# A state-space block and a routed feed-forward block on one core: both residual sums move to TensorE, with new orders of the head, the last step and the end

## The diff under test

- The residual of the first block, x scaled by its root, is written by ScalarE (new piece c1_xs) and added into the bank of `y @ W_out` by a matmul with the identity that opens the sum. The moments and the norm of that sum (c1_rr, c1_n) read PSUM.
- The residual of the second block, xf, is added into the bank of `h @ W2` by a matmul with the identity. The moments and the norm (c2_zstats, c2_n3) read PSUM.
- The banks of the pieces are listed by hand. A mask's bank is free once ScalarE has copied it.
- Some pieces move within a step. In the last step the masks of chunk 5 come sooner, its W2 matmuls go behind the last unit, and GpSimd does fewer mask multiplies in that step; gamma and beta of chunks 4 and 5 go from GpSimd to VectorE. The pieces of the end have a new order and new banks.
- In the head the diagonal matrices are built before the first dx instead of in unit 3, the first norm comes ahead of the second chunk's moments, and the matmuls of ld are split, with ld and wx ahead of zx2.

```diff
             "pe": [   (PLAN)
-                ["zx2", "zx3", "mask_1"],
-                ["a_tr", "mask_2"],
-                ["wx"],
-                [],
+                ["zx2", "zx3"],
+                ["mask_1"],
+                ["wx", "mask_2"],
+                ["a_tr"],
...
         HEAD = {
-            "pe": """a_tr@0 out_and_x zx0a@0 zx0b@0 zx1a@0 zx1b@0 zx2@0 first_ld wx@0 first_b:0 first_b:1 zx3@0 a_tr@1""",
-            "act": """winT:0 first_norm a_xT@0 a_norm@1 first_silu:0 ...
-            "dve": """a_stats@0 taps a_stats@1 first_norm winT:1 winT:2 x_copies negated sel out_copy first_dx first_coef""",
+            "pe": """a_tr@0 out_and_x zx0a@0 zx0b@0 zx1a@0 zx1b@0 first_ld:0 first_ld:1 wx@0 zx2@0 first_b:0 first_b:1 zx3@0 a_tr@1""",
+            "act": """first_norm winT:0 a_xT@0 a_norm@1 first_silu:0 ...
+            "dve": """a_stats@0 taps first_norm a_stats@1 winT:1 winT:2 x_copies negated sel out_copy diags first_dx:0 first_coef
+                first_dx:1""",
...
         LAST = {
             "pe": [...
-                   "w1_1@5 c2_ohT@5", "w1_2@5", "w2a@4", "w2b@4", "c1_tr@6 mask_0@5", "mask_1@5 mask_2@5", "skip@7", "w2a@5",
-                   "w2b@5"],
+                   "w1_1@5 c2_ohT@5", "w1_2@5", "mask_0@5", "mask_1@5 mask_2@5", "c1_tr@6 w2a@4", "w2b@4", "skip@7", "",
+                   ""],
             "pool": [...
-                     "c2_rs@4 hm_0@5 hm_1@5", "hm_2@5", "c2_gb@4", ""],
+                     "hm_0@5", "c2_rs@4", "", ""],
...
         TAIL = {
-            "pe": """mix:0 o1:0 w22:0 y14 score:0 y15 w01:0 wout:0 wout:1 ohT:0 m01:0 m2:0 w2:0 tr:0 tr:1 mix:1 mix:2
-                mix:3 o1:1 o1:2 o1:3 score:1 w22:1 w01:1 ohT:1 w01:2 w01:3 m2:1 m01:1 score:2 score:3 w2:1 ohT:2
-                ohT:3 w22:2 m01:2 w22:3 m2:2 m2:3 m01:3 w2:2 w2:3""".split(),
+            "pe": """y14 y15 mix:0 wout:0 wout:1 w2a@5 w2b@5 o1:0 w01:0 w22:0 score:0 tr:0 ohT:0 mix:1 m2:0 m01:0 tr:1
+                w01:1 w22:1 o1:1 w2:0 score:1 mix:2 mix:3 ohT:1 o1:2 o1:3 m2:1 m01:1 score:2 score:3
+                w2:1 ohT:2 w22:2 w22:3 m2:2 m01:2 ohT:3 w01:2 w01:3 m2:3 m01:3 w2:2 w2:3""".split(),
-            "dve": """c2_zstats@5 c2_gstats@4 gate:0 gate:1 oh:0 rr:0 rr:1 hm2:0 x1:0 hm01:0 x1:1 c2_gstats@5 z:0 g:0 oh:1
-                out:0 ...
+            "dve": """c2_gb@4 c2_gstats@4 gate:0 gate:1 rr:0 rr:1 x1:0 x1:1 oh:0 c2_zstats@5 hm2:0 hm01:0 c2_gb@5 z:0 oh:1
+                c2_gstats@5 ...
-            "pool": """c2_rs@5 c2_grs@4 r1:0 c2_out@4 r1:1 c2_gb@5 ...
+            "pool": """hm_1@5 c2_grs@4 hm_2@5 c2_out@4 r1:0 r1:1 ...
...
+            def c1_xs(n, par):
+                act.wait_ge(s[f"xres_loaded{par}"], 8 * (n - par) + 16)
+                wait(act, "a_rstd", n)
+                wait(act, "c1_wout", n - 1)
+                for t in range(NT):
+                    last = nc.scalar.activation(rr[:, t, :], xres[:, par, t, :], ACT.Copy, scale=roots[:, n % 4, 1, t:t + 1])
+                last.then_inc(s["c1_xs"], 1)
             def c1_n(n, par):
-                norm(n1, rr, 1, "c1_n")
+                norm(n1, tok("c1_wout"), 1, "c1_n")
             def c2_n3(n, par):
-                norm(n3, z2, 3, "c2_n3")
+                norm(n3, tok("w2a"), 3, "c2_n3")
...
             def c1_rr(n, par):
                 wait(dve, "c1_wout", n)
-                wait(dve, "c1_n", n - 1)
-                dve.wait_ge(s[f"xres_loaded{par}"], loads(n, par))
-                for t in range(NT):
-                    last = nc.vector.scalar_tensor_tensor(out=rr[:, t, :], in0=xres[:, par, t, :],
-                                                          scalar=roots[:, n % 4, 1, t:t + 1], in1=tok("c1_wout")[:, t, :],
-                                                          op0=ALU.mult, op1=ALU.add)
-                last.then_inc(s["c1_rr"], 1)
-                wait(dve, "c1_rr", n)
                 wait(dve, "c1_rs", n - 1)
-                stats(n, rr, 1, "c1_stats", "c1_mv")
+                stats(n, tok("c1_wout"), 1, "c1_stats", "c1_mv")
             def c2_zstats(n, par):
                 wait(dve, "c2_w2", n)
-                wait(dve, "c2_n3", n - 1)
-                nc.vector.tensor_tensor(z2[:, :, :], tok("w2a"), xf[:, n % 3], ALU.add).then_inc(s["c2_z2"], 1)
-                wait(dve, "c2_z2", n)
                 wait(dve, "c2_rs", n - 1)
-                stats(n, z2, 3, "c2_stats", "c2_mv")
+                stats(n, tok("w2a"), 3, "c2_stats", "c2_mv")
             def unit(n, u, in_b):   (VectorE)
-                if n == 0 and u == 3:
-                    diags()
...
             def c1_wout(n, par):
                 wait(pe, "yg_ready", n)
-                take("c1_wout", "c1_rr", n)
+                wait(pe, "c1_xs", n)
+                take("c1_wout", "c1_n", n)
+                nc.tensor.matmul(W["c1_wout"][:, :], ident[:, :], rr[:, :, :].rearrange("p i d -> p (i d)"),
+                                 start=True, stop=False)
                 for t in range(NT):
                     for i in range(HALVES):
                         last = nc.tensor.matmul(tok("c1_wout")[:, t, :], yg[:, i, t * 128:(t + 1) * 128], woutT[:, i, :],
-                                                start=(i == 0), stop=(i == HALVES - 1))
+                                                start=False, stop=(t == NT - 1 and i == HALVES - 1))
                 def piece_(n, par):   (masks)
-                    take(f"mask_{j}", "c2_hm", n, j + 1)
+                    take(f"mask_{j}", "c2_msb", n, j + 1)
                 def piece_(n, par):   (w2a, w2b)
                     if part == 0:
                         wait(pe, "c2_hm", n)
-                        take("w2a", "c2_z2", n)
+                        take("w2a", "c2_n3", n)
+                        nc.tensor.matmul(W["w2a"][:, :], ident[:, :], xf[:, n % 3, :, :].rearrange("p i d -> p (i d)"),
+                                         start=True, stop=False)
                     for t in (0, 1) if part == 0 else (2, 3):
                         for j in range(GROUPS):
                             last = nc.tensor.matmul(tok("w2a")[:, t, :], hm[:, j, t * 128:(t + 1) * 128], w2[:, j, :],
-                                                    start=(j == 0), stop=(j == GROUPS - 1))
+                                                    start=False, stop=(t == NT - 1 and j == GROUPS - 1))
```

More of the change, by code:

```diff
@@ L178, in build @@
             b_ready bu_ready decay_ready c_stored c_loaded0 c_loaded1 c_loaded2 c_loaded3 scanned prod_ready y_added y_skip yg_ready
-            c1_wout c1_rr c1_stats c1_mv c1_rs c1_n c1_x1 c1_xstats c1_xmv c1_xrs c1_xf c1_tr c1_xfT
+            c1_xs c1_wout c1_stats c1_mv c1_rs c1_n c1_x1 c1_xstats c1_xmv c1_xrs c1_xf c1_tr c1_xfT
             c2_mix c2_xm c2_o1 c2_tanh c2_score c2_oh c2_ohT_mm c2_ohT c2_w1 c2_h c2_mask c2_msb c2_hm
-            c2_w2 c2_z2 c2_stats c2_mv c2_rs c2_n3 c2_gb c2_gstats c2_gmv c2_grs c2_n4 c2_out
+            c2_w2 c2_stats c2_mv c2_rs c2_n3 c2_gb c2_gstats c2_gmv c2_grs c2_n4 c2_out
             t_gate t_wout t_rr t_r1 t_n1 t_x1 t_r2 t_xf t_tr t_xfT t_mix t_xm t_o1 t_tanh t_score t_oh t_ohT t_ohTc
@@ L234, in build @@
                 ["w1_1"],
-                ["w1_2"],
+                ["w1_2", "c1_xs"],
                 ["zx0"],
@@ L239, in build @@
                 ["zx1", "mask_0", "a_norm"],
[L240 to L243, removed]
+                ["silu_x", "silu_z"],
+                ["mask_1", "c1_n"],
+                ["mask_2", "coef", "hi"],
+                ["a_xT"],
                 ["mid"],
@@ L275, in build @@
                 ["c1_rs", "hm_0"],
-                ["hm_1"],
-                ["c1_x1"],
+                [],
+                ["c1_x1", "hm_1"],
                 ["rem1", "hm_2"],
@@ L307, in build @@
         HEAD = {
-            "pe": """a_tr@0 out_and_x zx0a@0 zx0b@0 zx1a@0 zx1b@0 zx2@0 first_ld wx@0 first_b:0 first_b:1 zx3@0 a_tr@1""",
-            "act": """winT:0 first_norm a_xT@0 a_norm@1 first_silu:0 first_silu:1 dt_act@0 decays:0 hi@0 decays:1 mid@0 silu_z@0
+            "pe": """a_tr@0 out_and_x zx0a@0 zx0b@0 zx1a@0 zx1b@0 first_ld:0 first_ld:1 wx@0 zx2@0 first_b:0 first_b:1 zx3@0 a_tr@1""",
+            "act": """first_norm winT:0 a_xT@0 a_norm@1 first_silu:0 first_silu:1 dt_act@0 decays:0 hi@0 decays:1 mid@0 silu_z@0
                 a_xT@1""",
-            "dve": """a_stats@0 taps a_stats@1 first_norm winT:1 winT:2 x_copies negated sel out_copy first_dx first_coef""",
+            "dve": """a_stats@0 taps first_norm a_stats@1 winT:1 winT:2 x_copies negated sel out_copy diags first_dx:0 first_coef
+                first_dx:1""",
             "pool": "a_rstd@0 a_rstd@1 rem1@0 S@0",
@@ L317, in build @@
             "pe": ["mix@5", "w1_2@4", "c2_o1@5 c2_ohT@4", "c1_wout@6", "mask_0@4 c2_score@5", "mask_1@4 mask_2@4", "w1_0@5",
-                   "w1_1@5 c2_ohT@5", "w1_2@5", "w2a@4", "w2b@4", "c1_tr@6 mask_0@5", "mask_1@5 mask_2@5", "skip@7", "w2a@5",
-                   "w2b@5"],
```

(87 more changed lines are left out.)

## What the kernel has to compute

```python
def attn(x, ...):                       # called with layernorm(x); x is 4 x 1024 x 128
    residual = x
    xn = x * rsqrt(mean(x * x) + EPS) * g
    x_s, z = split(xn @ W_in.T)         # 256 channels each
    xc = silu(causal_conv4(x_s) + conv_b)
    B_coef, C_coef, log_dt = split(xc @ W_x.T)      # 16, 16, 1
    dt = softplus(log_dt @ W_dt.T + b_dt)
    # for each of 16 states: h = exp(dt * A) * h + dt * B * xc;  y += h * C
    y = (y + xc * D) * silu(z)
    return residual + y @ W_out.T

def ffn(x, ...):                        # called with layernorm(x)
    xm = mix of three neighbouring tokens
    h = xm @ W1[p] + b1[p]              # 9 paths of 32
    idx = argmax(tanh(xm @ Wo1 + bo1) @ Wo2 + bo2)
    collapsed = h[idx] @ W2[idx] + b2[idx]
    return layernorm(x + collapsed) * gamma + beta

x = x + layernorm(attn(layernorm(x)))
x = x + layernorm(ffn(layernorm(x)))
```

## Baseline

| | us |
|---|---|
| median of 3 runs | 600.09 |
| lowest, highest | 599.9, 600.93 |
| the profiled execution's own time | 603.05 |
| its span in the trace | 601.3 |
| busy TensorE matmul | 500.0 (83%) |
| busy VectorE | 552.4 (92%) |
| busy ScalarE | 369.3 (61%) |
| busy GpSimd | 474.3 (79%) |

### One profiled run, no edit

The page is one execution under the profiler, slowest core; times in us unless marked ns, Lnnn a source line. Parts: engine busy times, 40 slices in busy tenths (PEclk is TensorE's granted clock), DMA queues, the critical chain, the costliest instruction groups (busy, mean ns, idle before and its releaser), DMA issues. The chain is left out here.

```text
span 601.3 us, 6454 instructions
## 1 busy us (share of the span) xinstructions
PE 500.0 (83%) x1541; PEld 239.7 (40%) x1541; DVE 552.4 (92%) x1028; ACT 369.3 (61%) x635; POOL 474.3 (79%) x450
## 2 busy tenths in 40 slices
PE   4887779767886899799988998899989994987693
PEld 2333324323342344254434444434434341444562
DVE  5399999999999999999999999999999999885646
ACT  3775863676458645966596857784696563533452
POOL 5058886798689968799889999899799978685713
PEclk9979999999999999989998999999999999899585
DMA  4051231223212221113022322222211213000100
GB/s 95 17 195 71 73 105 71 70 72 102 74 71 73 96 78 71 38 71 105 36 88 72 106 71 87 68 80 84 81 45 70 88 41 117 1 0 1 36 9 28
DMA packets 27589, 41.43 MB, mean 69 GB/s; under 512 B 5718, under 2 KB 19232, under 8 KB 27552
## 3 DMA queue, kind: packets, MB, share of 16 engines
q1 hardware_dynamic: 26752, 40.75, 20.5%
q10 hardware_dynamic: 800, 0.27, 0.2%
HBM read 38.65 MB, written 2.36 MB: 68 GB/s over the span
## 5 line engine op out<-in xcount | busy, mean ns | idle before, releaser
L645 POOL TENSOR_TENSOR prod<-h,csb 128x1024 f32<-128x1024 f32 x128 | 301.4, 2357 | 53.0 <-issue 29.1
L1449 PE MATMUL y_ps<-prod,ident 128*128 128x512 f32 x512 | 243.3, 599 | 1.8 <-DVE yg L1041 1.5
L837 ACT ACTIVATE decay<-dt,nega 128x512 f32<-128x512 f32 x256 | 167.2, 711 | 13.2 <-DVE h L1115 12.9
L1449 PEld LDWEIGHTS y_ps<-prod,ident 128*128 128x128 f32 x512 | 98.7, 194 | 84.1 <-issue 77.7
L1107 DVE TENSOR_TENSOR bu_ps<-b_ps,dx 128x512 f32<-128x512 f32 x128 | 86.5, 676 | 3.1 <-PE b_ps L1440 1.9
L1107 DVE TENSOR_TENSOR b_ps<-b_ps,dx 128x512 f32<-128x512 f32 x128 | 88.1, 688 | 0.0
L1440 PE MATMUL b_ps<-S,sel 99*128 99x512 bf16 x126 | 49.7, 395 | 39.0 <-DVE h L1115 38.9
L1115 DVE TENSOR_TENSOR_SCAN h<-decay,carry,bu_ps 128x512 f32<-128x512 f32 x64 | 81.3, 1271 | 0.0
L1115 DVE TENSOR_TENSOR_SCAN h<-decay,carry,b_ps 128x512 f32<-128x512 f32 x64 | 80.3, 1255 | 0.0
L1115 DVE TENSOR_TENSOR_SCAN h<-decay,bu_ps 128x512 f32<-128x512 f32 x64 | 77.5, 1210 | 0.1
L1115 DVE TENSOR_TENSOR_SCAN h<-decay,b_ps 128x512 f32<-128x512 f32 x64 | 76.4, 1194 | 0.0
(11 more groups left out here) (201 smaller groups left out, 685.0 us busy)
## 6 DMA issues: line engine op xcount, KB each, us to landing
csb<-c_rows SPq DMA_DIRECT2D x64, 512.0 KB, 3.7
xa<-in_L_attn_x_dram SPq DMA_DIRECT2D x8, 256.0 KB, 5.1
xres<-in_L_attn_x_dram SPq DMA_DIRECT2D x8, 256.0 KB, 4.8
out_dram<-ob SPq DMA_DIRECT2D x6, 256.0 KB, 2.5
out_dram<-ob SPq DMA_DIRECT2D x4, 128.0 KB, 1.8
win_n<-in_L_attn_W_in_dram ACTq DMA_DIRECT2D x1, 256.0 KB, 4.2
c_rows<-coef SPq DMA_DIRECT2D x8, 32.0 KB, 1.6
w<-in_L_ffn_W_dram SPq DMA_DIRECT2D x3, 48.0 KB
```

The source lines that it names most:

```text
L645: last = nc.gpsimd.tensor_tensor(prod[:, u % RING, :, :], h[:, u % RING, :, :], cbc, ALU.mult)
L837: nc.scalar.activation(decay[:, place, i, :], dt[:, par, i, :], ACT.Exp, scale=nega[:, i, u:u + 1]).then_inc(s["decay_ready"], 1)
L1449: last = nc.tensor.matmul(y_ps[i][:, :], ident[:, :], prod[:, u % RING, i, :], start=(u == 0), stop=(u == NS - 1))
```

## Measured

Faster: a run takes 2.8% less time than it did.

The changed kernel takes 582.64 us (median of 4 runs, 581.98 to 584.89) against 600.0 us; the ratio is 0.9716, with a 95% interval of 0.9686 to 0.9746. The span in the trace fell from 601.3 to 583.1 us.

What follows compares the result with a forecast made beforehand. The prediction took VectorE to set the pace of the middle steps. Its terms, 10 us there, 4.5 us in the head and 6 us at the end, sum to 20.5 us, from 600.1 to 579.5 us, range 571 to 588.

Steps and rivals of the forecast that it cites:

- Residuals off VectorE, 10 us: Middle steps: taking rr (7.7 us) and z (3.3 us) off VectorE, less 0.8 us for PSUM moments, saves 10 us.
- both engines have idle time in a step, so I count nothing for them: Middle steps: the replacing TensorE matmuls and, for rr, four scaled ScalarE copies were counted as costing no time.
- The way to the other side that the prediction named: Delayed TensorE queue in each step, PSUM bank held longer, last chain behind other work: 606 us; slower by over 0.2%: 0.04.
- Moments from PSUM, 0.8 us against: Middle steps: moments that now read PSUM were expected to take 0.8 us off the gain.
- Head, 4.5 us: Head: diagonals moved into VectorE's wait for dt save 3.3 us, and units start about 1.2 us sooner; 4.5 us.
- End, 6 us beside the last rr and z: End: less GpSimd work and y14, y15 first on TensorE bring the gate sooner; 6 us kept as gain.
- the 6 to 8 us forecast: End: the first gate was to come 6 to 8 us sooner against the last scan.

## Afterwards

### Why the prediction came out right in total and wrong in its parts

The forecast was 579.5 us; 582.64 us was measured, inside the range of 571 to 588. The total came out by luck: the first of its terms was too large by most of its 10 us, the terms for the head and the end were too small, and these errors nearly cancel.

- **Residuals off VectorE, 10 us: mostly not seen.** The prediction took VectorE as the pace of every step and counted the 7.7 us of rr and 3.3 us of z as time. In the six steps between the first and the seventh gate the kernel gained 0.1 us. In the first two, which have no W2 sum, the term came true: each is 1.1 us shorter, as much as rr took in a chunk. The other four are 2.1 us longer together. The step that failed is "both engines have idle time in a step, so I count nothing for them". A share of idle time over a step says nothing of a queue that is served in order. In these four steps GpSimd stood 1.9 to 3.1 us in front of x1 (the sum of norm and residual), which the change had put ahead of a mask multiply; in the step looked at, that multiply was ready 1.5 us before x1 began. TensorE then stood 3.3 to 3.4 us in front of W2, and the B that VectorE needed stood behind that: VectorE waited 8.6 us for B in all, against 1.9 us before. This was the main reason why the change did not bring more. It is shown by an experiment: with that one mask multiply put ahead of x1 the kernel took 575.3 us, 7.4 us less than the changed kernel, and the same six steps were 7.8 us shorter than before the change. Running the identity matmul ahead of the wait, and nothing else, gave 579.2 us. The rr and z of these six steps come to 9.3 us by the same rows (six times 1.1 and four times 0.67), so the size of the term was near, and an order took it away. The way to the other side that the prediction named, TensorE's in-order queue delayed in each step, is what happened, at the W2 sum and not at W_out.
- **Moments from PSUM, 0.8 us against: did not come.** The moments of 128x128 took 281 ns from SBUF and 280 ns from PSUM. The Trainium skill, Perfetto Trace Analysis, "Optimizing Scalar/DVE Operations", gives VectorE a larger overhead per instruction on PSUM (about 125 ns against 60); this case's rows do not show it for these moments, and the measurement decides. For ScalarE the Trainium skill has PSUM as the nearer side in the same section, and the trace agrees: the norm took 483 ns a tile from SBUF and 452 ns from PSUM.
- **Head, 4.5 us: too small, 6.2 us.** The diagonals moved into VectorE's wait as forecast. The units start 3.1 us sooner, not 1.2: besides the split ld, the sixteen matmuls of zx0 and zx1 begin 0.74 us sooner and end 1.5 us sooner. Up to 0.8 us of this varies between executions: in three other runs with the same head these sixteen took 7.15 to 7.98 us, and here 7.11.
- **End, 6 us beside the last rr and z: too small.** From the seventh gate to the end the kernel gained 11.9 us. The gate of the last chunk came 7.5 us sooner against the last scan, within the 6 to 8 us forecast. With the old order of the last step and the end the kernel took 588.9 us, so this order is worth 6.3 us. The other part was not foreseen: even in the old order, the last step was 4 us shorter and the part behind the last gate 3.3 us shorter than before the change. In the last step VectorE was busy 2.35 us less (rr once and z twice are gone) and waited 1.3 us less for a B. In front of that B, TensorE had stood 5.1 us in the kernel before, until a mask multiply on GpSimd was done; with the changed banks, where a mask's bank is free once ScalarE has copied it, it did not stand there. No run changes the banks alone. Behind the last gate, TensorE had lost time at half its clock before, in a stretch where it ran 21 matmuls in 6 us; in the kernel with the old order it ran 34 in the same stretch at full clock.

The main cause of the measured outcome is the new order of the head, of the last step and of the end. The two sums alone, with the head and the end as before, took 596.5 us, 3.5 us less than the kernel before; the new head on top of it gave 588.9 us (7.6 us, of which 2.1 us because the old head is longer with the new banks), and the new order of the last step and the end gave 582.6 us (6.3 us). In the trace the gain of 18.2 us lies in the same places: 6.2 us up to the first gate, 11.9 us behind the seventh and 0.1 us between them.

TensorE's half clock plays a part before and after the change. In the changed kernel the granted clock was 0.50, its level of 1.2 GHz, for 2.5 us behind a standstill of 3.3 us, and twelve matmuls then took 2.77 us; they took 1.60 us at 1.00, its level of 2.4 GHz, in the same place before. The Trainium skill, TensorE: Matmul & The Clock Gate, "Part 1: The HAM clock gate", has the engine at 1.2 GHz when it has been idle and at 2.4 GHz when it has been busy; the trace agrees here.

What stays open: how much of the 3 us between the traces of the same end (48.0 us behind the last gate in the changed kernel, 44.8 and 44.7 us with the multiply or the identity moved) comes back in each execution, and why the old head ran its sixteen matmuls more slowly with the new banks.

### What to carry to other kernels

Work taken from the busiest engine is worth its time only if nothing in an in-order queue of a less busy engine then stands in front of what the busiest one needs. So after such a change, look at the first new wait of the busiest engine and follow it back: here through TensorE's W2 sum to a GpSimd list in which an operation that was ready stood behind one that was not. Matmuls that need not wait, such as an identity that opens a sum, belong ahead of the wait, where they also shorten a standstill that can cost TensorE its clock.

### What the runs showed of the hardware

- The three scalings with which VectorE makes diag_mk took 2.8 us in unit 3, beside a GpSimd product that ran from 38.72 to 41.16 us, and 0.67 us in the head, while GpSimd did nothing. In the trace before:

```profile
38.72 2.44 POOL L645 TENSOR_TENSOR prod<-h,csb 128x1024 f32<-128x1024 f32 x1 [1.16 <-DVE h L1115]
```

```profile
38.86 2.77 DVE L1033 TENSOR_SCALAR diag_mk<-ident,mk 128x128 f32<-128x128 f32 x3
```

  The same shows in the end of the changed kernel, where gamma and beta of chunk 4 are now on VectorE. The add of beta took 2.71 us beside a product on GpSimd, and 0.69 us for chunk 5, at 551.88 us, while GpSimd did nothing. The product itself took 2.65 us, against 2.36 us on average; it began while the multiply by gamma was still running on VectorE:

```profile
530.13 0.67 DVE L1124 TENSOR_TENSOR g<-n,gam 128x512 f32<-128x512 f32 x1
530.34 2.65 POOL L654 TENSOR_TENSOR prod<-h,csb 128x1024 f32<-128x1024 f32 x1 [0.49 <-issue]
...
530.83 2.71 DVE L1126 TENSOR_TENSOR g<-g,bet 128x512 f32<-128x512 f32 x1
...
551.88 0.69 DVE L1126 TENSOR_TENSOR g<-g,bet 128x512 f32<-128x512 f32 x1
```

  The Trainium skill, SBUF — State Buffer, "SBUF: two separate sides", has a pair of ports that VectorE (in its two-port modes, or with two inputs from SBUF) and GpSimd share, and the later operation blocked until the other is done; these rows agree with it, though no run here separates that cause.
- Standstills of TensorE of 3.3 to 3.4 us in front of the W2 sum were followed by matmuls at half speed in all four steps of the changed kernel. In the kernel with the sums alone and in the one with the old last step and end, there were eight such standstills of 3.0 to 3.4 us. Six were followed by a slower set of twelve (2.14 to 2.77 us), and two, of 3.31 and 3.32 us, by one of 1.50 us. Those of 1.9 to 2.1 us with the mask multiply ahead of x1 were followed by it in two of four (twelve matmuls 2.71 and 2.77 us, or 1.50 us).
